# Pacing the gathers of a relation layer: POOL waits once in three gathers, for three at a time

**Profile.** How to read it: one execution, slowest core, us unless ns; L and a number is a source line. 1 busy time by engine, 2 the same in 40 slices (tenths; PEclk the granted TensorE clock), 3 DMA queues, 4 the chain that set the end, 5 groups by cost and what they waited for, 6 DMA issues and landing times. The chain is left out here.

```text
span 9260.8 us, 147096 instructions
## 1 busy us (share of the span) xinstructions
PE 6458.1 (70%) x38830; PEld 4522.4 (49%) x38831; DVE 6235.6 (67%) x16834; ACT 4851.4 (52%) x11241; POOL 5338.2 (58%) x4893
## 2 busy tenths in 40 slices
PE   6988888885798973355555555555787777777774
PEld 3555555553677863345555554544663333333332
DVE  7999999995888872466666666666874444444443
ACT  5777777772677752233333333333435555555542
POOL 5888888884555554555555555555125555555555
PEclk9999999997898985555565555566558888888886
DMA  5444444442111112222222222222211212121211
GB/s 123 75 70 72 73 73 73 73 69 57 34 22 22 22 28 45 39 43 45 45 45 46 46 44 45 45 45 45 69 57 50 55 50 55 50 55 50 55 50 45
DMA packets 626461, 487.11 MB, mean 53 GB/s; under 512 B 513289, under 2 KB 530030, under 8 KB 616344
## 3 DMA queue, kind: packets, MB, share of 16 engines
q0 software_dynamic: 281600, 185.95, 16.0%
q1 hardware_dynamic: 342455, 293.43, 10.9%
q10 hardware_dynamic: 2304, 6.55, 0.3%
HBM read 303.43 MB, written 182.13 MB: 52 GB/s over the span
## 5 line engine op out<-in xcount | busy, mean ns | idle before, releaser
L1601 POOL DMA_INDIRECT tile_rows<-att_row_table,src_by_tile x1620 | 1528.5, 943 | 1373.4 <-PE banks L2270 747.0
L977 POOL DMA_INDIRECT acc<-val,idx x1116 | 1722.5, 1543 | 378.1 <-issue 318.1
L2270 PE MATMUL banks<-tile_rows,prob 128*128 x4032 | 899.7, 399 | 1356.7 <-ACT prob L2211 525.0
L3033 POOL DMA_INDIRECT rows_l<-relation_table,idx x1302 | 1244.2, 956 | 1004.9 <-DMA rows_l<-relation_table,idx 528.1
L3238 PE MATMUL banks<-h_parts,dense_onehot 128*128 128x448 bf16 x6510 | 1413.0, 377 | 560.7 <-ACT dense_onehot L2985 560.7
L748 PE MATMUL banks<-part 128*128 128x490 bf16 (+1 forms) x7440 | 1569.0, 366 | 218.4 <-DVE part L831 211.3
L2270 PEld LDWEIGHTS banks<-tile_rows,prob 128*128 128x128 f32 x4032 | 821.5, 304 | 1453.0 <-issue 1452.8
L3238 PEld LDWEIGHTS banks<-h_parts,dense_onehot 128*128 128x128 bf16 x6510 | 648.5, 104 | 1257.0 <-issue 753.6
L748 PEld LDWEIGHTS banks<-part 128*128 128x128 bf16 x7440 | 694.1, 97 | 996.0 <-DVE part L831 272.4
L2319 DVE TENSOR_TENSOR banks<-banks,piece_att_dst 128x1024 f32<-128x1024 f32 x252 | 310.3, 1231 | 871.8 <-remote 838.3
L3150 DVE TENSOR_TENSOR h_nodes<-banks,dense_mask_j 128x448 f32<-128x448 f32 x310 | 193.5, 624 | 1043.5 <-PE banks L3238 862.4
(11 more groups left out here) (449 smaller groups left out, 12513.0 us busy)
## 6 DMA issues: line engine op xcount, KB each, us to landing
src_rows<-src_by_column SPq DMA_DIRECT2D x63, 1152.0 KB
piece_sums<-kept_l SPq DMA_DIRECT2D x252, 264.0 KB
running_sums<-run SPq DMA_DIRECT2D x62, 832.0 KB
attr<-in_edge_attr SPq DMA_DIRECT2D x61, 624.0 KB
tile_rows<-att_row_table,src_by_tile POOLq DMA_INDIRECT x1620
rows_l<-relation_table,idx POOLq DMA_INDIRECT x1302
dense_code_rows<-src_by_column SPq DMA_DIRECT2D x62, 320.0 KB
acc<-val,idx POOLq DMA_INDIRECT x1116
```

What stands on the lines that cost most here:

```text
L977: e.indirect_dma_start(acc_d[k], bass.IndirectOffsetOnAxis(ap=idx[h][:, r:r + 1], axis=0), val[h][:, r, :], None, compute_op=ALU.add).then ...
L1601: e.indirect_dma_start(to, None, hx_d, bass.IndirectOffsetOnAxis(ap=src_col[:, t:t + 1], axis=0))\
L2270: last = e.matmul(summed(r), prob[u % 2][:, r, :], flat[:, bass.ds(cols[r], W1)], start=True, stop=True)
L3033: e.indirect_dma_start(g[h][:, r, :], None, y3_d, bass.IndirectOffsetOnAxis(ap=idx[h][:, r:r + 1], axis=0))\
```

**Starting point.**

| | us |
|---|---|
| median of 3 runs | 9264.99 (9260.93 to 9268.61) |
| profiled execution | 9262.6 |
| its span | 9260.8 |
| PE busy | 6458.1 (70%) |
| DVE busy | 6235.6 (67%) |
| POOL busy | 5338.2 (58%) |
| ACT busy | 4851.4 (52%) |
| gathers of the relation stage (L3033), 1302 | 1244.2 busy, 1004.9 idle ahead of them |

**Task.**

```python
def _L3_gnn_ref(x, edge_index, edge_type, W_rel, W_self, b_self):
    out = x @ W_self.T + b_self
    src = x[edge_index[0]]
    msg = jnp.zeros((src.shape[0], W_rel.shape[1]), dtype=x.dtype)
    for r in range(W_rel.shape[0]):
        msg = msg + jnp.where((edge_type == r)[:, None], src @ W_rel[r].T, 0.0)
    out = out.at[edge_index[1]].add(msg)
    return jax.nn.relu(out)
...
h = jnp.maximum(_layernorm(x, axis=-1), 0.0)
x = x + _L3_gnn_ref(h, edge_index, edge_type_3, L3_gnn_W_rel, L3_gnn_W_self, L3_gnn_b_self)
```

**Modification.** Gathers r = 0 to 20 of a half set form groups of three. All gathers of a group count on one semaphore, and groups alternate between the two. Only the first gather of a group waits, from the third group on, for all gathers of the group two back. The full counts (`LANDED`) become 12 and 9 gathers in place of 11 and 10.

```diff
-            LANDED = [-(-NGA // 2), NGA // 2]
+            LANDED = [3 * -(-NGA // 6), 3 * (NGA // 6)]
...
                             for r in range(NGA):
-                                if r > 1:
-                                    e.wait_ge(s_rows[h][r % 2], i * 16 * LANDED[r % 2] + 16 * (r // 2))
+                                n, k = r // 3 % 2, r // 3
+                                if r % 3 == 0 and k > 1:
+                                    e.wait_ge(s_rows[h][n], i * 16 * LANDED[n] + 48 * (k // 2))
                                     e.sem_inc(s_pace, 1)
                                 e.indirect_dma_start(g[h][:, r, :], None, y3_d,
                                                      bass.IndirectOffsetOnAxis(ap=idx[h][:, r:r + 1], axis=0))\
-                                 .then_inc(s_rows[h][r % 2], 16)
+                                 .then_inc(s_rows[h][n], 16)
```

**Effect.** New time over old: 1.0422, so slower.

| | before | after |
|---|---|---|
| median of 8 runs each, us | 9264.4 | 9651.29 (9637.23 to 9672.1) |
| span of the profiled execution, us | 9260.8 | 9648.4 |
| first to last gather of the relation stage, us | 2230.3 | 2600.1 |

The change made the kernel slower: 1.0422 times the time before, with a 95% interval of 1.041 to 1.0433. Of the 387.6 us that the span grew, 369.8 us lie between the first and the last gather of the relation stage. Another 19 us are in the wait from there to the gathers of the last stage, which grew from 18.6 to 37.6 us.

The account below looks back on a forecast made before the run. POOL's gather issue was taken to bound the relation stage: 27.1 us plus a 0.7 us stall, 27.8 us a half set, against 36.0. Saving 8.2 us over nearly 62 half sets, about 510 us, gave 8755 us, between 8670 and 8880.

Parts of the forecast that it names:

- The gathers would start 1.29 us apart: Relation stage, POOL: gathers would start at the last stage's unpaced 1.29 us instead of 1.71, giving 27.1 us a half set.
- the waits are covered: Relation stage: some 3.9 us from a gather's start to the wait needing it covers an ordinary landing.
- PE comes next: Relation stage: PE's five unheld tiles, 4.73 us apart, need 23.6 us a half set, close behind POOL, which sets the period.
- the 27.8 forecast: Relation stage: expected us per half set, 27.1 at POOL's unpaced rate plus an estimated stall of about 0.7.
- The 49 gathers of the last stage: Last stage: these gathers wait for nothing among themselves and start 1.29 us apart, the pace taken for the relation stage.
- Strongest way to the other side: Relation stage: six gathers in flight stretch POOL's issue, a third to 3 us; some 39 us a half set, 9450 us; slower 0.03.
- The range, 8670 to 8880 us: Whole kernel: 8670 is the unpaced floor with PE at full clock; 8880 means a third of the gain is lost.
- store stalls: Relation stage, store of the running sums: POOL stood 2.50 us before; a stall of about 0.7 us was kept.
- PE's chain: Relation stage: with stalls in the store, a place where a third of the gain could be lost, giving 8880 us.

**Why the prediction was wrong.**

**The main cause.** The change let POOL issue the gathers of a half set 1.25 us apart, where the wait for the gather two back had held them to 1.73 us on average. Some ten gathers into such a run (12.7 us at the earliest) PE's next product starts up to 3.5 us behind the one before, and PE's finished tiles are taken up by DVE late: 51 of the 310 tiles by over 6 us and up to 24.3 us, where before none was late by 1 us. The late tiles alone are enough: with a third of PE's products no gap was left between them, 62 tiles were still over 6 us late, and the kernel (one run) took 1.033 times the time before. DVE's dense rows, ACT's turn and with it the indices for POOL's next half set then come late: POOL, faster by 10 us a half set in its own work, waited 16 us for indices, and the half set went from 36.0 to 42.0 us. With everything as changed but a small write of POOL behind each gather, which put them 1.51 us apart, the gaps vanished, no tile was over 5.9 us late, and the kernel took 0.9745 of the time before, in place of 1.0422.

**Point by point.**

- *The gathers would start 1.29 us apart, since the waits are covered.* Right: 1.26 us, and the waits for landed rows fell from 528.1 to 50.3 us.
- *PE comes next, with five tiles 4.73 us apart, 23.6 us a half set, so POOL sets the period.* This is the step that failed. The 4.73 us were read in a stretch with gathers 1.7 us apart and taken as PE's own, and nothing was set down for a finished tile that reaches DVE late. In the trace after, a tile that waits for nothing took 13.1 us in place of 4.15, and DVE took up 51 tiles over 6 us late. So not POOL's issue but the chain from PE over DVE and ACT back to POOL's indices set the period, 42.0 us in place of the 27.8 forecast. What PE delivers depends on what POOL does beside it.
- *The 49 gathers of the last stage run unpaced at 1.29 us, so that pace is free.* It is free for POOL (0.94 us each in the median before, and only the first waited). The row says nothing about the other engines, and a half set with PE at work was never seen at that pace.
- *Strongest way to the other side: six gathers in flight stretch POOL's own issue, 9450 us.* The time was near to that, the mechanism was another: POOL's issue kept its median of 0.95 us. Nor is it the six in flight: with each gather waiting for the one three back, three of a half set in flight at most, the kernel took 1.043 times the time before, with the same gaps.
- *The range, 8670 to 8880 us, let a third of the gain go in store stalls or in PE's chain.* PE's chain was the right place, but it took more than the whole gain. The granted clock of TensorE, between its two levels on average, went with PE's work: 0.86 of full speed between 8000 and 8500 us before, with PE busy for 368 of 500 us, 0.80 after (337 us), and 0.95 with the gathers 1.51 us apart (421 us). That the clock had a part in the loss isn't shown.

**What could have warned.** The trace before held the same sign in another stage. In the attention layer POOL also issues gathers back to back, and once a run had gone on for 18 us, a product of PE that waited for nothing stood for 2.24 us (timeline of the kernel before):

```profile
5006.75 0.94 POOL L1601 DMA_INDIRECT tile_rows<-att_row_table,src_by_tile  x1 [1.86 <-issue]
...
5024.23 0.94 POOL L1601 DMA_INDIRECT tile_rows<-att_row_table,src_by_tile  x1 [0.30 <-issue]
5025.43 0.22 PE L2245 MATMUL banks<-ident_bf,tags_l 128*128 128x128 bf16 x1
5027.89 0.22 PE L2245 MATMUL banks<-ident_bf,tags_l 128*128 128x128 bf16 x1 [2.24 <-issue]
```

**What was ruled out.** The number of gathers in flight, by the kernel that waits for the gather three back. Rows and bytes: with half the rows a gather the kernel was slower still (1.064 times the time before), at gathers 1.21 us apart. The store of the running sums: in 36 of the 41 runs of gathers with gaps it comes only after the first gap or not at all, and spacing the gathers removed them though as many stores ran. POOL being busy as such: with the small writes POOL worked 88% of the time (440.98 of 500 us) without a gap in PE's tiles, and after the change, with gaps, 48% (238.38 of 500 us). Instruction loading is a natural suspect: the Trainium skill ("Runtime: NRT & Kernel Launch", section "Instruction fetch mechanics") says that a sequencer fetches its next block of instructions through a DMA queue of its own. A fetch held behind gathers would starve PE in just this way. The trace speaks against it: between 7600 and 8800 us after the change only the gathers' queue and that of SP's transfers carried packets, and no instruction queue did.

**What stays open.** What exactly fills up. Each gather put 32 packets through its queue, 16 of data and 16 of 4 bytes, with all rows and with half of them. The Trainium skill ("DMA: Bandwidth & Descriptors", section "Why a DMA increments its semaphore by 16 and not by 1") says of POOL's transfers that all 16 engines post their count whatever the transfer's shape; the packet counts agree, and that fits a cost that goes by gathers and not by rows. Whether the counts, the making of the descriptors or something else in the issue takes what PE and SP need was not separated. Nor is it known why PE and SP are held and DVE and ACT go on: in one half set after the change, ACT began 0.1 us behind DVE's running sum, which ended at 8221.04, and worked on its one-hot tiles without a break from 8224.48 to 8230.38 us, while PE's products came one at a time. Every time on record comes with a span and a granted clock from the profiler, so whether its recording has a part is open too. That a backlog builds up and drains is argued from the onset after some ten gathers, and from the run in which a rest after every seventh gather (1.25 us apart otherwise, 1.47 us on average) left no gap, no tile over 3.3 us late, and took 0.9806 of the time before; no row shows the backlog itself.

**Expectations of the experiments that also missed.** The write that put the gathers 1.51 us apart was to put them at least 1.65 us apart and to give 9200 us or more; it gave 9104.26 us, since it took part of POOL's own pause. For the same reason a smaller write put them 1.31 us apart and not 1.5, and that was no better than 1.25 us (1.0471 of the time before). With a third of PE's products I expected 27 to 35 us a half set; it was 40.1, because finished tiles are handed on late too (DVE waited 17.40 us for one that had ended before the wait began). With the wait for the gather three back, 9550 to 9700 us were expected and 9749.0 measured.

**What to carry to other kernels.**

A wait that paces one engine may protect another: before taking waits out of a stream of indirect transfers, look for stretches of the same trace in which that stream already runs unpaced for long, and see there how the other engines do, not only the one that issues. Idle time inside a group of instructions that waits for no semaphore (here "issue" between products of one tile) points to something outside the program's dependencies. And look at the other end of each semaphore too: here finished work that the next engine took up late was enough for nearly the whole loss, also where PE showed no gap. If the wait is only needed for its pace, a short rest every few gathers, or a small write behind each, keeps most of the protection at a smaller price: here a half set took 33.1 and 32.0 us, in place of 36.0 with the wait.

**What the runs showed of the hardware.**

- A run of indirect gathers by POOL holds up PE, and SP, once it has gone on for some ten gathers at 1.20 to 1.31 us each (median). At 1.51 us on average, and in runs of seven at 1.25 us with rests, no gap stood between PE's products.
- Held PE products start mostly a multiple of 0.7 us behind the one before (208 of 233, up to 3.5 us), where 0.19 us is the median. Of SP's register and semaphore instructions in the stage 100 of 379 took 0.65 to 0.75 us after the change; before the longest took 0.29 us.
- DVE takes up PE's finished tiles late, by up to 24.3 us after the change and up to 34.6 us with the wait for the gather three back. With the gathers 1.51 us apart the delays are shorter but there (3.0 us in the median, at most 5.9); at 1.73 us, before, no tile was over 1 us late.
- POOL itself showed next to nothing: 0.947 us a gather in the median, 0.942 before.
- A write of POOL of 0.38 us behind a gather of 0.95 us lengthened the pace only from 1.25 to 1.49 us (medians), since the pause ahead of the next gather shrank from 0.30 to 0.16 us.
